# Column numbers of two chunks spread by one 256-wide matmul in a graph-and-session kernel

## Chip, cores and metric

One core of a Trainium2 chip. The metric is the device time of one execution in microseconds; before the change its median over 3 runs is 3249.11 us (3247.16 to 3253.48).

## What is computed

A recommender's forward pass (N = 12500 items, D = 128, 200000 edges sorted by row, 1024 sessions of 50 positions). Two graph layers, each a sparse product and a row norm, then a soft attention over each session's items and the scores of every session against all items:

```python
def spmm(h):
    return jax.ops.segment_sum(adj_val[:, None] * h[adj_col], adj_row, num_segments=N)
h = E; acc = E
for _ in range(2):
    h = _l2norm(spmm(h)); acc = acc + h
graph_item_embs = acc / 3
...
select = 12.0 * _l2norm(sess_emb)
scores = select @ _l2norm(graph_item_embs).T
```

## The kernel before, in words

**Tiling of the edges.** The 200000 edges are cut into groups, all in the order of the rows, so that the sums of one group fall into a window of 128 rows of the transposed accumulator accT. 6 groups stand alone at the head; then come 18 periods of 6 direct groups (8 x 128 edges each) and 3 parts (12 x 128 edges each); a tail of 320 edges ends it.

**A direct group** costs GpSimd 8 indirect gathers of 128 rows (`gather`, L620), whose indices ScalarE copies into a ring (`columns`, L1003) once the group that used that ring place has been summed; VectorE makes 8 selection matrices (`select_group`, L1308), TensorE sums 8 f32 matmuls (`sum_group`, L702, two passes each in the profile), VectorE adds the result to accT (`add_group`, L1316; `add_blocks` for parts, L1323).

**A part** isn't gathered. The whole table of item rows lies in SBUF (gnat), and the part's 1536 edges are sorted on the chip, in the period before it is used and in the first layer only, into 25 chunks of 128 slots (32 slots for each of 4 blocks of the table). `sort_pieces` (VectorE) and `sort_sums` (TensorE) do it in steps beside the units of the period: hot matrices (L1345), order (TensorE, L755), pairs, ranks (L1372, L1375), a check (L1386, L759), ninths (L1394, L1396, TensorE L764), decode (L1402 to L1419). Its last step, `sort_place` in unit 18, takes the transposed table of column numbers (TensorE, L769) out of PSUM into bcol (L1424), as f16: partition = chunk of the period, free = slot. Then sorted_groups counts up, on which TensorE, ScalarE, VectorE and SP's queue wait before they use the next period.

**A unit** is 3 or 4 chunks of a part; a part has 7 units (3, 4, 3, 4, 3, 4, 4 chunks), a period 21, a layer 378. For each, in a pipeline written out by hand:
1. `spread_columns` (TensorE, L712): for each chunk a matmul with one column of a one-hot matrix (pick16), broadcast to 128 columns, as weights and the period's bcol as moving operand. It copies the chunk's row of column numbers to all 128 partitions of bcol_ps.
2. `distances` (ScalarE, L1010) and `one_hots` (ScalarE, L1023): |number − partition|, then relu(1 − distance): the chunk's one-hot matrix.
3. `block_rows` (TensorE, L723): 4 matmuls into 4 column tiles of the array for each chunk fetch the rows, f32 in two passes.
4. `copy_rows` (ScalarE, L1017) out of PSUM; `block_selects` (VectorE, L1330) makes the selection by row and value; `block_sums` (TensorE, L735) sums them into the part's bank.

TensorE's order in `unit(u)` is: spread of u+1, block rows of u, block sums of u−1. ScalarE's is distances of u+1, copy of u, one-hots of u+1. Between the units come the direct groups (one for every 3.5 units), in the first layer the sorting steps of the next period, and in both layers the work on finished quads of 512 rows (norms, L1040, L1507; transposes, L808; in the second layer also products, L826, and splits, L1540).

**Start.** VectorE's `constants` makes the small tables; its fourth count of constants_made (L1249) is what TensorE waits for before its first group and ScalarE before its loop. `weights` (L1277) is done in the alone groups.

**End.** After the layers the sessions gather 50 rows each, and 25 score tiles of 512 columns (L950 to L952, f16) per batch of 128 sessions are made and stored.

**Buffers.** Big ones (accT, gnat, arena, temps, stages, small) are carved into tiles that live at different times; a number of small ones have a place of their own.

Of the kernel before, what the change touches and what calls it, by code (L numbers as in the profile page):

```python
# [7 lines left out]
AX = mybir.AxisListType  # L8
# [11 lines left out]
def session_graph_scores(nc, items, inputs, alias, adj_row, adj_col, adj_val, E, pos_emb,  # L20
                         w1, w2, glu1_w, glu1_b, glu2_w, scores):
    P = 128
    N, D = E.shape
# [85 lines left out]
    with ExitStack() as ctx:  # L109
# [23 lines left out]
        temps = sb("temps", [P, 4 * QR + SHARED + 3 * D])  # L133
# [14 lines left out]
        place_f = take(P)  # L148
        row_i = rowrel.bitcast(I32)

        take = carve(stages)
        bsel = take(2 * CU * W).rearrange("p (k c w) -> p k c w", k=2, c=CU)
# [6 lines left out]
        pick16 = take(P // 2).bitcast(F16)  # L159
        lane = take(1)  # L160
# [10 lines left out]
        glu_sb = take(2 * D).rearrange("p (w d) -> p w d", w=2)  # L171
        pos_sb = take(D, L)
# [33 lines left out]
        inner, erank, eslot = (sb(n, [P, EDGES]) for n in ("inner", "erank", "eslot"))  # L206
        earlier = sb("earlier", [P, BQ * BQ])
        earlier_pairs = earlier[:, :].rearrange("p (r x) -> p r x", x=BQ)
        marks = sb("marks", [P, 6 * PART])
# [7 lines left out]
        bcol = sb("bcol", [P, PERIODS * P], F16)  # L217
        idx_ring = sb("idx_ring", [P, SETS, Q], I32)
        idx_flat = idx_ring[:, :, :].rearrange("p s q -> p (s q)")

        first_i = sb("first_i", [1, NG], I32)
# [4 lines left out]
        rowm = sb("rowm", [P, BQ])  # L226
# [12 lines left out]
        posT = sb("posT", [P, L])  # L239
# [4 lines left out]
        selT = sb("selT", [P, 2, P], F16)  # L244
        beta = sb("beta", [P, L])
        sn = sb("sn", [P, 4])
# [445 lines left out]
        def _(pe):  # L692
# [143 lines left out]
            def weights():  # L836
                pe.wait_ge(constants_made, 3)
                pe.wait_ge(loaded["weights"], 16 * 6)
                tr(py[0][:, 0:L], pos_sb, ident[0:L, 0:L])
                for w in range(2):  # L840
                    last = tr(py[0][:, (w + 1) * P:(w + 2) * P], glu_sb[:, w, :], ident[:, :])
                last.then_inc(wt_ps, 1)
                pe.wait_ge(wt_sb, 1)
                mm(py[0][:, 3 * P:3 * P + L], w1_sb[:, 0, :], posT[:, :], start=True, stop=True).then_inc(wt_ps, 1)
# [337 lines left out]
        def _(dve):  # L1182
# [31 lines left out]
            link(v.tensor_copy(first_f, first_i[:, :]))  # L1214
# [21 lines left out]
            def constants():  # L1236
                dve.wait_ge(constants_made, 3)
                mark(v.memset(place_f, 0.0))
                mark(v.memset(every, 1.0))
                mark(v.memset(plus_one, 1.0))  # L1240
                mark(v.memset(all_ok[:, :], 1.0))
                mark(v.tensor_copy(pick16, ident[:, :]))
                link(v.tensor_tensor(lane_of, ident[:, :], iota[:, 0:P], ALU.mult))
                link(v.tensor_reduce(lane, lane_of, AX.X, ALU.add))
                mark(v.tensor_scalar(before, iota[:, 0:P], lane[:, 0:1], None, ALU.is_gt))
                mark(v.tensor_tensor(earlier_pairs, iota[:, 0:BQ].unsqueeze(2).broadcast_to([P, BQ, BQ]),
                                     iota[:, 0:BQ].unsqueeze(1).broadcast_to([P, BQ, BQ]), ALU.is_gt))
                link(v.tensor_scalar(minus_lane, lane, -1.0, None, ALU.mult))
                dve.sem_inc(constants_made, 1)  # L1249

            def tables():

                dve.wait_ge(loaded["last"], 16 * (GP + 2))
                link(v.tensor_tensor(span_i, last_i, first_i[:, :], ALU.subtract))
# [5 lines left out]
                link(v.tensor_scalar(span_i, first_i[:, :], QR.bit_length() - 1, None, ALU.arith_shift_right))  # L1260
# [14 lines left out]
            def weights():  # L1275
                dve.wait_ge(wt_ps, 1)
                mark(v.tensor_copy(posT[:, :], py[0][:, 0:L]))  # L1277
# [70 lines left out]
            def sort_pairs(n):  # L1348
# [6 lines left out]
                v.tensor_tensor(flat, flat, earlier[:, :].unsqueeze(1).broadcast_to([P, PART, BQ * BQ]), ALU.mult  # L1355
                                ).then_inc(sort_step, 1)
                dve.wait_ge(sort_step, sort_at(n, 9 + PART))
                v.tensor_reduce(inner[:, :], pairs.rearrange("p a r x -> p (a r) x"), AX.X, ALU.add).then_inc(sort_step, 1)
# [18 lines left out]
            def sort_slots(n):  # L1377
                dve.wait_ge(sort_step, sort_at(n, S_CODES + 2 * PART))
                v.tensor_tensor(erank[:, :], erank[:, :], inner[:, :], ALU.add).then_inc(sort_step, 1)
                dve.wait_ge(sort_step, sort_at(n, S_RANK - 4))  # L1380
                v.scalar_tensor_tensor(eslot[:, :], etile_i, float(TILE), erank[:, :], ALU.mult, ALU.add).then_inc(sort_step, 1)
                v.tensor_reduce(most_rank, erank[:, :].rearrange("p (a r) -> p a r", r=BQ), AX.X, ALU.max).then_inc(sort_step, 1)
# [359 lines left out]
```

## Time and profile before

| | |
|---|---|
| median of 3 runs | 3249.11 us (3247.16 to 3253.48) |
| the profiled execution's own time | 3247.54 us |
| its span | 3245.8 us |
| TensorE matmul busy | 2681.4 us, 83%, 36959 instructions |
| TensorE weight load busy | 2269.1 us, 70%, 36960 |
| VectorE busy | 2174.9 us, 67%, 7090 |
| ScalarE busy | 1654.8 us, 51% |
| GpSimd busy | 2065.5 us, 64% |
| mean granted TensorE clock | 0.908 of full speed |

PE is TensorE's matmul, PEld its weight load, DVE VectorE, ACT ScalarE, POOL GpSimd, SP SyncE, a name with q the sequencer of an engine. The weight load overlaps the matmul. A matmul's end is modelled and matmuls overlap, so the length of one is a latency, and start to start is what it costs. The profile is cut into stages by time: start and head to about 155 us, first layer to about 1380, turn to 1560, second layer to about 2830, then sessions and scores.

### The profile page before, as it was taken

How to read it: one execution, taken by the hardware profiler on the slowest of the kernel's cores; microseconds unless marked ns; L12 is line 12 of the kernel's file. 1: busy time of each engine (PE TensorE's matmuls, PEld its weight loads, DVE VectorE, ACT ScalarE, POOL GpSimd, SP SyncE). 2: the span in 40 equal slices, each digit the busy share in tenths (PEclk: the TensorE clock that was granted, in tenths of full speed). 3: DMA queues.
4: the chain of work that ended last, by engine and by line, in shares of the span. 5: the costliest groups of instructions: out<-in, count | busy, mean ns of one | idle time of the engine just before them, and what ended most of it. 6: DMA issues, size and time to landing. Idle time of an engine off the chain costs nothing.

```text
span 3245.8 us, 104802 instructions
## 1 busy us (share of the span) xinstructions
PE 2681.4 (83%) x36959; PEld 2269.1 (70%) x36960; DVE 2174.9 (67%) x7090; ACT 1654.8 (51%) x3593; POOL 2065.5 (64%) x2040
## 2 busy tenths in 40 slices
PE   4889888989988889895888888888888888825767
PEld 4777777778877778784677777777777777614444
DVE  5788888887888888863466666666656666525544
ACT  1455555555555545551455655665656656523444
POOL 6776666666666666664776665665656657347640
PEclk7899999998999999996799999999999999956778
DMA  7421111111111111114222222222222222159995
GB/s 136 63 51 51 46 45 49 46 46 47 45 46 49 46 47 49 48 46 125 53 71 63 59 60 61 65 62 60 59 63 62 62 65 60 46 70 95 142 154 192
DMA packets 201665, 219.59 MB, mean 68 GB/s; under 512 B 103896, under 2 KB 155186, under 8 KB 201234
## 3 DMA queue, kind: packets, MB, share of 16 engines
q0 software_dynamic: 68224, 146.21, 22.6%
q1 hardware_dynamic: 133010, 67.11, 7.5%
q8 instruction: 335, 5.49, 0.7%
q14 instruction: 96, 0.79, 0.1%
HBM read 168.30 MB, written 44.87 MB: 66 GB/s over the span
## 4 chain that ended last, share of the span: by engine, by line
PE 46%; DVE 17%; issue 14%; POOL 9%; ACT 6%; DVEq 5%; DMA 3%; SPq 0%; POOLq 0%; ACTq 0%
PE py L723 15%; PE win L735 7%; POOL arena L620 6%; PE win L702 6%; PE py L735 6%; DVE stages L1330 5%; PE pt L764 4%; ACT arena L1023 3%; DVE arena L1308 3%; POOL gnat L620 3%; PE pm L712 2%; DVE temps L1372 2%; DMA gnat<-gm_scratch,cidx 2%; PE py L702 1%; DVEq L1330 1%
## 5 line engine op out<-in xcount | busy, mean ns | idle before, releaser
L620 POOL DMA_INDIRECT arena<-in_L_rec_E,idx_ring x916 | 995.9, 1087 | 457.0 <-issue 263.3
L620 POOL DMA_INDIRECT arena<-h_scratch,idx_ring x916 | 876.6, 957 | 474.8 <-issue 303.3
L1330 DVE TENSOR_SCALAR stages<-arena,stages 128x128 f32<-128x128 f32 x2700 | 771.0, 362 | 421.6 <-PE win L735 241.2
L723 PE MATMUL py<-gnat,arena 128*32 128x128 f32 x21600 | 774.7, 283 | 87.3 <-ACT arena L1023 68.3
L723 PEld LDWEIGHTS py<-gnat,arena 128*32 128x32 f32 x21600 | 562.5, 112 | 193.0 <-ACT arena L1023 131.3
L1010 ACT ACTIVATE arena<-pm,stages 128x512 f16<-128x512 f32 (+1 forms) x756 | 484.3, 641 | 318.9 <-PE pm L712 285.2
L735 PE MATMUL win<-stages 128*128 128x128 f32 x3600 | 557.7, 298 | 61.8 <-DVE stages L1330 61.8
L1308 DVE TENSOR_SCALAR arena<-arena 128x128 f32<-128x128 f32 x1840 | 498.6, 356 | 135.6 <-issue 70.6
L735 PEld LDWEIGHTS win<-stages 128*128 128x128 f32 x3600 | 459.7, 199 | 170.0 <-DVE stages L1330 99.0
L1017 ACT COPY stages<-py 128x512 f32<-128x512 f32 (+1 forms) x756 | 407.7, 539 | 319.9 <-PE py L723 248.3
L1023 ACT ACTIVATE arena<-arena,stages 128x512 f32<-128x512 f16 (+1 forms) x756 | 512.9, 678 | 1.0 <-issue 0.9
L702 PE MATMUL win<-arena 128*128 128x128 f32 (+1 forms) x3088 | 429.2, 292 | 84.3 <-DMA arena<-h_scratch,idx_ring 34.8
L702 PEld LDWEIGHTS win<-arena 128*128 128x128 f32 (+1 forms) x3088 | 390.5, 203 | 108.7 <-issue 61.2
L1003 ACT COPY idx_ring<-arena 128x8 int32 (+1 forms) x230 | 45.0, 197 | 603.7 <-PE win L702 422.6
L735 PE MATMUL py<-stages 128*128 128x128 f32 x1800 | 271.9, 293 | 24.6 <-DVE stages L1330 23.6
L712 PE MATMUL pm<-bcol,stages 128*128 (+1 forms) x2700 | 282.1, 224 | 0.0
L735 PEld LDWEIGHTS py<-stages 128*128 128x128 f32 x1800 | 223.5, 194 | 76.1 <-DVE stages L1330 46.8
L712 PEld LDWEIGHTS pm<-bcol,stages 128*128 128x128 f16 x2700 | 222.2, 103 | 9.8 <-issue 0.8
L764 PE MATMUL pt<-small,temps 128*128 128x50 f32 x1296 | 165.6, 281 | 25.3 <-DVE small L1396 25.3
L764 PEld LDWEIGHTS pt<-small,temps 128*128 128x128 f32 x1296 | 162.3, 202 | 28.7 <-DVE small L1396 28.7
L620 POOL DMA_INDIRECT arena<-gm_scratch,cidx x100 | 96.2, 962 | 92.6 <-DMA gm_scratch<-temps 62.4
L620 POOL DMA_INDIRECT gnat<-gm_scratch,cidx x100 | 95.9, 959 | 43.9 <-issue 30.2
(213 smaller groups left out, 2298.6 us busy)
## 6 DMA issues: line engine op xcount, KB each, us to landing
scores<-stages SPq DMA_DIRECT2D x24, 768.0 KB, 21.6
arena<-in_L_rec_E,idx_ring POOLq DMA_INDIRECT x916
arena<-h_scratch,idx_ring POOLq DMA_INDIRECT x916
gm_scratch<-temps SPq DMA_DIRECT2D x48, 256.0 KB, 2.4
h_scratch<-temps SPq DMA_DIRECT2D x24, 256.0 KB
small<-in_L_rec_E SPq DMA_DIRECT2D x24, 256.0 KB
scores<-arena SPq DMA_DIRECT2D x8, 768.0 KB, 3.3
arena<-gm_scratch,cidx POOLq DMA_INDIRECT x100, 15.5
```

Of the source, the lines that this page charges most:

```text
L620: nc.gpsimd.indirect_dma_start(dst, None, src, bass.IndirectOffsetOnAxis(ap=index, axis=0)).then_inc(s, 16)
L702: last = mm(banks[bank], gath[0:parts, s, :], sel[0:parts, s, :], start=k == 0, stop=k == columns - 1)
L712: last = mm(bcol_ps[:, c * P:(c + 1) * P], pick16[:, b:b + 1].broadcast_to([P, P]), bcol[:, bass.ds(i * P, P)], start=True, stop=True)
L723: last = mm(brow_ps[at, c * D:(c + 1) * D], oh[:, c * P + j * TILE:c * P + (j + 1) * TILE], gnat_b[:, min(b % CH * LANES + j, BLK - 1), :] ...
L735: last = mm(banks[PART_BANK[u // PU]], brows[:, u % 2, c * D:(c + 1) * D], bsel[:, u % 2, c, :], start=b % CH == 0, stop=b % CH == CH - 1)
L764: last = mm(slots_ps[:, a, :, :], slot_hot[:, e % 2, c, :], recs[:, e % 2, c, :, :], start=part + c == 0, stop=part + c == BQ - 1)
L1010: nc.scalar.activation(dist[:, 0:n], bcol_ps[:, 0:n], ACT.Abs, bias=minus_lane).then_inc(dist_done, 1)
L1017: nc.scalar.copy(brows[:, u % 2, 0:n], brow_ps[:, 0:n]).then_inc(brow_ready, 1)
L1023: nc.scalar.activation(oh[:, 0:n], dist[:, 0:n], ACT.Relu, bias=plus_one[:, 0:1], scale=-1.0).then_inc(oh_ready, 1)
L1308: v.tensor_scalar(sel[:, j * Q + k, :], iota[:, 0:W], rowrel[:, bass.ds(c + k, 1)], val[:, bass.ds(c + k, 1)], ALU.is_equal, ALU.mult).the ...
L1330: v.tensor_scalar(bsel[:, u % 2, c, :], iota, brow[:, at], bval[:, at], ALU.is_equal, ALU.mult).then_inc(bsel_ready, 1)
L1372: v.tensor_tensor(block_hot[:, es, :], block_hot[:, es, :], order_ps[:, a, :].unsqueeze(1).broadcast_to([P, BQ, BLK]), ALU.mult).then_inc( ...
```

## The change

In `spread_columns` two neighbouring chunks of a unit are spread by one matmul that moves 256 columns. Its weights come from pick_two, whose column b has a one at b and at b+1; a unit's odd chunk out still uses pick16 and 128 columns. For that bcol holds each chunk's row of numbers twice: the first copy is zero for chunks that stand second in a pair, the second copy zero for the others (in_pair holds the two masks). `sort_place` writes both by a product. `constants` makes pick_two and in_pair. Besides, small buffers with a place of their own move into arena (inner, erank, eslot, earlier, marks, the ring of indices, rowm, first_i), temps (selT, beta, sn) and stages (glu_sb, pos_sb; posT takes lane_of's place), which makes room for a bcol of twice the size.

```diff
-        temps = sb("temps", [P, 4 * QR + SHARED + 3 * D])
+        temps = sb("temps", [P, 4 * QR + SHARED])
...
+        inner, erank, eslot = (take(EDGES) for _ in range(3))
+        earlier = take(BQ * BQ)
+        marks = take(6 * PART)
+        idx_flat = take(SETS * Q).bitcast(I32)
+        rowm = take(BQ)
+        first_i = take(NG, 1).bitcast(I32)
...
         take = carve(stages)
+        glu_sb = stages[:, 0:2 * D].rearrange("p (w d) -> p w d", w=2)
+        pos_sb = stages[0:L, 2 * D:3 * D]
...
+        pick_two = take(P // 2).bitcast(F16)
+        in_pair = take(2)
...
-        bcol = sb("bcol", [P, PERIODS * P], F16)
+        bcol = sb("bcol", [P, PERIODS * 2 * P], F16)
...
-        posT = sb("posT", [P, L])
+        posT = lane_of[:, 0:L]
...
-                for c, b in enumerate(chunks(u)):
-                    last = mm(bcol_ps[:, c * P:(c + 1) * P], pick16[:, b:b + 1].broadcast_to([P, P]),
-                              bcol[:, bass.ds(i * P, P)], start=True, stop=True)
+                here = chunks(u)
+                for c in range(0, len(here), 2):
+                    b, pair = here[c], here[c:c + 2]
+                    pick = pick_two if len(pair) == 2 else pick16
+                    last = mm(bcol_ps[:, c * P:(c + len(pair)) * P], pick[:, b:b + 1].broadcast_to([P, P]),
+                              bcol[:, bass.ds(i * (2 * P), len(pair) * P)], start=True, stop=True)
...
                 mark(v.tensor_copy(pick16, ident[:, :]))
+                mark(v.memset(pick_two[:, P - 1:P], 0.0))
+                mark(v.tensor_tensor(pick_two[:, 0:P - 1], ident[:, 0:P - 1], ident[:, 1:P], ALU.add))
+                link(v.memset(lane_of, 0.0))
+                odd = lane_of[:, 0:CHUNKS].rearrange("p (a c) -> p a c", c=CH)
+                for u in range(PU):
+                    for b in chunks(u)[1::2]:
+                        mark(v.memset(odd[:, :, b:b + 1], 1.0))
+                dve.wait_ge(vchain, steps[0])
+                link(v.tensor_tensor(lane_of, lane_of, ident[:, :], ALU.mult))
+                link(v.tensor_reduce(in_pair[:, 1:2], lane_of, AX.X, ALU.add))
+                mark(v.tensor_scalar(in_pair[:, 0:1], in_pair[:, 1:2], 0.0, None, ALU.is_equal))
                 link(v.tensor_tensor(lane_of, ident[:, :], iota[:, 0:P], ALU.mult))
...
                 dve.wait_ge(place_done, n + 1)
-                v.tensor_copy(bcol[:, bass.ds(n * P, P)], place_ps).then_inc(sort_step, 1)
+                v.tensor_tensor(bcol[:, bass.ds(n * (2 * P), 2 * P)].rearrange("p (x s) -> p x s", x=2),
+                                place_ps.unsqueeze(1).broadcast_to([P, 2, P]),
+                                in_pair.unsqueeze(2).broadcast_to([P, 2, P]), ALU.mult).then_inc(sort_step, 1)
```

## Rows read from the trace of the kernel before

**Rows 1.** Table by stretch of both layers; busy us (and instructions) per engine, clock, DMA
```profile
155.00:1380.00 1225.00, 1095.83 (x16333) 967.32 (x16325) 996.47 (x3115) 635.42 (x1301) 836.70 (x767) 0.95 0.19 47
...
1560.00:2830.00 1270.00, 1106.37 (x16988) 955.34 (x16991) 808.58 (x2765) 760.74 (x1687) 827.56 (x865) 0.96 0.24 61
```

**Rows 2.** Chain of waits by line, of the first layer and of the second
```profile
by line: PE py L723 13.7%; issue 13.6%; DVE stages L1330 10.3%; PE pt L764 10.0%; PE win L702 7.1%; PE py L735 7.0%; PE win L735 5.8%; DVE temps L1372 5.1%; DVE arena L1308 4.6%; DVEq L1330 2.9%; PE pm L712 2.5%; DVEq L1308 1.9%; ACT arena 
...
by line: PE py L723 22.1%; issue 12.9%; PE win L735 11.5%; PE py L735 7.8%; PE win L702 7.4%; ACT arena L1023 6.9%; DVE arena L1308 3.4%; PE pm L712 2.8%; ACT temps L1040 2.6%; PE py L702 2.4%; DVE stages L1330 1.9%; POOL arena L620 1.7%; P
```

**Rows 3.** One line's instructions: count, shortest/median/longest ns, first and last start
```profile
L712 PEld LDWEIGHTS pm<-bcol,stages x2700: 95/98/277, 85.2 to 2826.8; 128*128 128x128 f16 x193
L712 PE MATMUL pm<-bcol,stages x2700: 217/220/315, 85.3 to 2826.9; 128*128 x172, 128*128 128x128 f16 x21
...
L723 PE MATMUL py<-gnat,arena x21600: 269/273/424, 96.3 to 2830.2; 128*32 128x128 f32 x199
...
L1507 DVE TENSOR_TENSOR temps<-pt,rn x50: 424/692/693, 209.2 to 2861.3; 128x512 f32<-128x512 f32 x48, 128x256 f32<-128x256 f32 x2
```

**Rows 4.** Timeline of TensorE in a period of the first layer
```profile
1003.84 2.02 PE L702 MATMUL win<-arena 128*128 128x128 f32 x16
1005.69 0.39 PE L712 MATMUL pm<-bcol,stages 128*128 x4
1006.01 0.86 PE L723 MATMUL py<-gnat,arena 128*32 128x128 f32 x24
1006.80 1.16 PE L735 MATMUL win<-stages 128*128 128x128 f32 x8
...
1023.17 0.33 PE L712 MATMUL pm<-bcol,stages 128*128 x3
```

**Rows 5.** Timeline of TensorE in the last scores, 14 such rows in a row
```profile
3233.68 0.38 PE L952 MATMUL win<-accT,selT 128*128 128x512 f16 x1
...
3236.48 0.38 PE L950 MATMUL py<-accT,selT 128*128 128x512 f16 x1
```

**Rows 6.** Table by stretch, of L712 alone: PE busy (count), PEld busy (count), clock, DMA
```profile
155.00:1380.00 1225.00, 123.28 (x1182) 97.33 (x1182) 0.95 0.19 47
1560.00:2830.00 1270.00, 140.59 (x1347) 110.53 (x1347) 0.96 0.24 61
```

**Rows 7.** Timeline of VectorE around the cast of the column numbers
```profile
1019.95 0.27 DVE L1424 CAST bcol<-pt 128x128 f32 x1
1021.42 1.12 DVE L1330 TENSOR_SCALAR stages<-arena,stages 128x128 f32<-128x128 f32 x4 [1.20 <-PE py L735]
```

**Rows 8.** Timeline of all engines at the start
```profile
24.32 0.06 DVE L1240 MEMSET stages<- 128x1 f32 x1
...
24.43 0.30 DVE L1243 TENSOR_TENSOR stages<-ident,arena 128x128 f32<-128x128 f32 x1
...
24.76 0.29 DVE L1244 TENSOR_REDUCE stages<-stages 128x1 f32<-128x128 f32 x1
...
25.93 3.75 PE L702 MATMUL win<-arena 128*128 128x128 f32 x16 [14.31 <-DVEq L1249]
...
29.79 0.20 ACT L1003 COPY idx_ring<-arena 128x8 int32<-128x8 int32 x1 [4.36 <-PE win L702]
...
49.30 0.94 POOL L620 DMA_INDIRECT arena<-in_L_rec_E,idx_ring  x1 [0.30 <-issue]
...
56.41 0.69 DVE L1394 TENSOR_TENSOR temps<-arena,eslot 128x512 f32<-128x512 f32 x1 [2.86 <-PE pt L764]
```

**Rows 9.** Timeline of TensorE in two stretches at the lower clock level
```profile
95.69 0.64 PE L712 MATMUL pm<-bcol,stages 128*128 128x128 f16 x4
96.25 1.51 PE L723 MATMUL py<-gnat,arena 128*32 128x128 f32 x24
...
436.85 0.18 PE L759 MATMUL pt<-marks,stages 128*128 128x3 f16 x1 [3.17 <-DVE marks L1386]
437.13 3.48 PE L702 MATMUL py<-arena 128*128 128x128 f32 x16
```

More of the change, by code:

```diff
@@ L170, in session_graph_scores @@
         shared = take(SHARED)
-        glu_sb = take(2 * D).rearrange("p (w d) -> p w d", w=2)
-        pos_sb = take(D, L)
         take = carve(temps)
@@ L204, in session_graph_scores @@
         code_i, ccol_i, crow_i = (take(CHUNKS).bitcast(I32) for _ in range(3))
[L206 to L209, printed above, removed]
         most_row, most_rank, over_rank, okb, badb = (marks[:, x * PART:(x + 1) * PART] for x in range(5))
@@ L225, in session_graph_scores @@
         all_ok = sb("all_ok", [1, 1])
-        rowm = sb("rowm", [P, BQ])
         ident = sb("ident", [P, P])
@@ L243, in session_graph_scores @@
         w2_sb = sb("w2_sb", [P, 1])
-        selT = sb("selT", [P, 2, P], F16)
-        beta = sb("beta", [P, L])
-        sn = sb("sn", [P, 4])
+        take = carve(temps)
+        selT = take(P).bitcast(F16).rearrange("p (k s) -> p k s", k=2)
+        beta = take(L)
+        sn = take(4)
         win = [ps(f"win{j}") for j in range(SETS)]
@@ L843, in weights @@
                 pe.wait_ge(wt_sb, 1)
-                mm(py[0][:, 3 * P:3 * P + L], w1_sb[:, 0, :], posT[:, :], start=True, stop=True).then_inc(wt_ps, 1)
+                mm(py[0][:, 3 * P:3 * P + L], w1_sb[:, 0, :], posT, start=True, stop=True).then_inc(wt_ps, 1)
             QUAD_SLOTS = {"rows": (1, 4), "total": (2, 5), "products": (2, 5), "unit": (3, 5)}
@@ L1213, in _ @@
             dve.wait_ge(loaded["first"], 16 * (GP + 2))
-            link(v.tensor_copy(first_f, first_i[:, :]))
+            link(v.tensor_copy(first_f, first_i))
             dve.sem_inc(first_ready, 1)
@@ L1276, in weights @@
                 dve.wait_ge(wt_ps, 1)
-                mark(v.tensor_copy(posT[:, :], py[0][:, 0:L]))
+                mark(v.tensor_copy(posT, py[0][:, 0:L]))
                 link(v.tensor_copy(gluT[:, :, :], py[0][:, P:3 * P].rearrange("p (w f) -> p w f", w=2)))
@@ L1354, in sort_pairs @@
                 flat = pairs.rearrange("p a r x -> p a (r x)")
-                v.tensor_tensor(flat, flat, earlier[:, :].unsqueeze(1).broadcast_to([P, PART, BQ * BQ]), ALU.mult
+                v.tensor_tensor(flat, flat, earlier.unsqueeze(1).broadcast_to([P, PART, BQ * BQ]), ALU.mult
                                 ).then_inc(sort_step, 1)
                 dve.wait_ge(sort_step, sort_at(n, 9 + PART))
-                v.tensor_reduce(inner[:, :], pairs.rearrange("p a r x -> p (a r) x"), AX.X, ALU.add).then_inc(sort_step, 1)
+                v.tensor_reduce(inner, pairs.rearrange("p a r x -> p (a r) x"), AX.X, ALU.add).then_inc(sort_step, 1)
             def sort_codes(n):
@@ L1378, in sort_slots @@
                 dve.wait_ge(sort_step, sort_at(n, S_CODES + 2 * PART))
[L1379 removed]
+                v.tensor_tensor(erank, erank, inner, ALU.add).then_inc(sort_step, 1)
                 dve.wait_ge(sort_step, sort_at(n, S_RANK - 4))
[L1381 to L1382 removed]
+                v.scalar_tensor_tensor(eslot, etile_i, float(TILE), erank, ALU.mult, ALU.add).then_inc(sort_step, 1)
+                v.tensor_reduce(most_rank, erank.rearrange("p (a r) -> p a r", r=BQ), AX.X, ALU.max).then_inc(sort_step, 1)
                 dve.wait_ge(sort_step, sort_at(n, S_RANK - 2))
```

9 lines of the change are left out of this document (4 added, 5 removed).

## The prediction

> **What bounds the kernel now.** I read the table by stage first, and the chain of waits by stage beside it. The two propagation layers take 1225 and 1270 us of 3245.8 [rows 1]; TensorE's matmul is busy in 89% and 87% of them, VectorE in 81% and 64%. The chain [rows 2] says how these shares combine: in the first layer it goes through TensorE's lines (L723, L764, L702, L735, L712) for 46% of the time and through VectorE's (L1330, L1372, L1308 and their sequencer steps) for a quarter; in the second TensorE's listed lines have 54%, with ScalarE's one-hots (L1023) next. In both layers the line that the change rewrites, L712, is on the chain for only 2.5% of 1225 us and 2.8% of 1270 us: 30.6 + 35.6 = 66 us. That is the whole sum that can be argued about directly.
>
> **The spread, counted.** A part's 25 chunks fall into units of 3, 4, 3, 4, 3, 4 and 4. A unit of 4 becomes two 256-wide matmuls, one of 3 a 256-wide and a 128-wide. Per part 25 instructions become 14, over 3 parts, 18 periods and 2 layers 2700 [rows 3] become 1512. So 1188 matmuls and 1188 weight loads go, 1188 pairs stay, and every column still streams.
>
> What is one removed pair of instructions worth? One L712 matmul lasts 220 ns in the profile [rows 3], but that is its latency. What counts is start to start: a group of four covers 0.39 us [rows 4], so (0.39 − 0.22)/3 = 0.056 us each. A 128x512 f16 matmul starts every (3236.48 − 3233.68)/13 = 0.2154 us [rows 5]. The line through both is 0.415 ns a column and about 2.9 ns an instruction; it puts a 256-wide one at 0.109 us. Two narrow ones cost 0.112, so a pair saves 2.9 ns, and 1188 of them 3.4 us. The weight loads themselves, 98 ns each [rows 3], give nothing: the four in a row start every 0.056 us although each lasts 98 ns, so they lie under the matmuls.
>
> On the chain this line has 66 us of the (1182 + 1347) x 0.056 = 142 us that its starts take in the two layers [rows 2, 6], 0.47. Saving on the chain: 3.4 x 0.47 = **1.6 us**. Bounds: 0 if ScalarE and VectorE pace the unit anyway, 3.4 if every group is critical. ScalarE's distances (L1010) wait for the last spread matmul: before, 3 x 0.056 + 0.220 = 0.388 us after the first start; after, 0.109 + 0.220 + 0.053 = 0.382. No new wait comes from that side.
>
> **The table of column numbers.** Once a period the cast of 128x128 out of PSUM (L1424, 0.27 us [rows 7]) becomes a product of 128x256. The nearest row is a two-input 128x256 product from PSUM, 0.424 us, the least of L1507 [rows 3]. So +0.15 us, 18 times, 2.8 us of VectorE. I cost it at nothing. Behind the cast of 1019.95 VectorE waits 1.20 us for TensorE [rows 7], and the first spread that reads the new table starts at 1023.17 [rows 4], 2.95 us after the cast ended. TensorE's transpose (L769), which feeds the cast, comes as before. All engines and SP's queue, which wait for the period's sorting, therefore see it in time. If that cover were gone it would cost 2.8 us; a gain I exclude, as no work goes from VectorE.
>
> **The start.** VectorE gets 17 more instructions before its fourth count of the constants, for which TensorE and ScalarE wait: a sum, a product and a reduction, each about the 0.33 us from the product at 24.43 to the reduction at 24.76 [rows 8]; a comparison and the memset of lane_of, some 0.1 each; 12 small memsets, between 0.03 us (half overlapped) and 0.10 each around the 0.06 that one lasts. Together 1.6 to 2.4 us; I take 1.9, with the 0.06. TensorE's first group, which now starts at 25.93 by that very release (14.31 us of waiting), starts 1.9 us later. I cost this at nothing as well: the group's sum lets ScalarE write the indices of the fourth group at 29.79, while GpSimd comes to their first gather, its 25th, at 49.30: 19.5 us of slack. VectorE, which enters its sorting 1.9 us later, next stands 2.86 us before 56.41, waiting for TensorE [rows 8], and more after it. If all this cover were gone: 1.9 us.
>
> **Tables rehoused.** No instruction, shape or queue changes; indices and row numbers come from another address. The GLU weights and positions land in stages, which the first selections (L1330) of period 0 only overwrite once VectorE has copied the transposes out. Nothing; what hides it is that these loads and their order stay as they are.
>
> **Sum.** 3247.54 for the profiled execution (span 3245.8), minus 1.6, is 3245.9. The median of the three runs is 1.6 higher, 3249.1: minus 1.6 gives **3247.5**. About 0.2%, 6.5 us, is what a measurement of this kernel can tell from no change, so I forecast none.
>
> **A rule that speaks otherwise.** The rows say that a load is hidden at 0.056 us a matmul. The Trainium skill (TensorE: Matmul & The Clock Gate, Back-to-back issue gap) gives for streams of load and matmul in real kernels some 81 ns at N=128 and 131 ns at N=512, and an isolated gap of N/2.4 + 2.5 ns. By its first figures, interpolated, a pair would save 64 ns, an estimate of 76 us in all and 36 on the chain; by its second, 3.0 us in all. The trace here follows the second.
>
> **Rivals.**
> (a) *The loads pace the spread.* Each removed load would give back up to its 98 ns: 1188 x 0.098 x 0.47 = 55 us, time **3194**. For it: weight loads are busy 967 of the first layer's 1225 us [rows 1]. Against it: 0.056 us from start to start. The Trainium skill (TensorE: Matmul & The Clock Gate, Back-to-back issue gap), with its 81 ns, is a milder form of it.
> (b) *The switch to the column tiles is timed from the last matmul's start.* Block rows (L723) begin after the last spread matmul: a group of four from 1005.69 to 1006.01, 0.32 us [rows 4], of which 3 x 0.056 are pitches, so 0.15 behind the last start. If that 0.15 stayed with a last matmul of 256 columns, the 432 units of four would each gain 0.053: 23 us, on the chain 10.8, time 3247.5 − 10.8 = **3236.7**. Against it: in a stretch at the lower clock level, where a stream of 0.053 takes 0.107, the same switch takes 95.69 to 96.25 less 3 x 0.107, 0.24 us [rows 9]; it grows by 0.09, more than the one stream, so it has clocked work of the array in it and no fixed time. And leaving L723, whose pass streams 0.053 us longer (273 against 220 ns [rows 3]), the start of L735 comes 0.20 behind the last L723 start (1006.01 + 0.86 − 0.27 to 1006.80): both are the stream plus 0.095. The Trainium skill (TensorEngine Tiling (Array Packing), Key Properties) says that changing the tiling mode drains TensorE; by that the sum stays.
> (c) *Slower: the clock falls more often.* In the first layer TensorE stands 3.17 us before L759 while VectorE sorts; behind that the granted clock is at the lower of its two levels, and a direct group (L702) covers 3.48 us where another covers 2.02 [rows 4, 9]. A fall of that kind costs 1.5 us, and a VectorE that comes 0.15 us later, or TensorE groups in another rhythm, might bring more of them. One more in every second of the 17 later periods is 9 x 1.5 = 13.5 us: **3261**. It decides from six more falls (9 us less the 1.6 saved, over the 6.5). For it: mean clock 0.95 in this layer [rows 1]. Against it: the wait before L759 is made by other instructions, and the added product lies in another stretch of the period.
> (d) *The covers don't hold.* 2.8 + 1.9 us: 3247.5 + 4.7 = **3252.2**, still no change.
> (e) *The change doesn't do what it says,* because the pair ends in two passes: a 256-wide f16 matmul in one pass has a 512-wide one for a neighbour, which starts every 0.2154 us [rows 5]. Its time would be 3249.
>
> **How the numbers follow.** Forecast and (d) and (e) together 0.81, of which (d) 0.09 and (e) 0.01; (a) 0.03; (b) 0.07; (c) 0.09. Of the 0.81 I let 0.05 fall below and 0.04 above the 0.2% bound, as the three runs alone spread over 6.3 us. Faster 0.03 + 0.07 + 0.05 = 0.15, slower 0.09 + 0.04 = 0.13, same 0.72. The range takes in the whole of the forecast's own bounds (3245.7, all 3.4 us of TensorE saved, to 3252.2) with the runs' spread, and reaches to near (b) and towards (c), of which, with (a), some 0.17 stays outside: 3239 to 3257.
>
> **What would show it.** L712 with 1512 matmuls, of which 1188 last about 0.273 us; a pair's two starts 0.109 us apart; block rows of a unit of four 0.31 us behind its first spread (0.26 if (b) holds); L1424's successor at 0.42 us with idle time behind it; TensorE's first group at about 27.8; the 25th gather still at 49.3; mean clock of both layers within 0.01. It is wrong if the layers' length moves by more than some 3 us each, above all with the same counts and another clock, or if start to start of the wide matmuls isn't near 0.109.

## The result and the profile after

The changed kernel takes **3357.15 us** (median of 4 runs, 3346.38 to 3359.84), where the kernel before takes 3248.82 on the same chip (4 runs, 3247.16 to 3253.48): a ratio of 1.0325, with a 95% interval of 1.0303 to 1.0347. It is slower by 3.3%, 108 us between the medians, where no change was forecast. The profiled execution has a span of 3344.4 us against 3245.8, so 98.6 us are to be found. Times here and below are medians of runs in the chip's faster state: one run of a_128_then_0, 3359.20 us at a clock of 0.796, was in the slower state and is left out, and the state of the three kernels with a single run isn't known.

The heads of the profile page and its lines on the queues that carry instructions, after:

```profile
span 3344.4 us, 102443 instructions
...
PE 2712.0 (81%) x35771; PEld 2224.0 (66%) x35772; DVE 2180.5 (65%) x7107; ACT 1657.1 (50%) x3593; POOL 2051.8 (61%) x2040
...
q8 instruction: 349, 5.72, 0.7%
q14 instruction: 172, 1.41, 0.1%
```

The last two lines before:

```profile
q8 instruction: 335, 5.49, 0.7%
q14 instruction: 96, 0.79, 0.1%
```

1188 matmuls and 1188 weight loads are gone (36959 − 35771) and VectorE has its 17 more. TensorE's matmul is busy 31 us longer with fewer instructions, VectorE 5.6 and ScalarE 2.3 us longer, GpSimd 13.7 us shorter; that is no load that makes 98.6 us. The kernel is longer and emptier. The table by stretch, of the windows of [rows 1], says the same, with the clock in it:

```profile
155.00:1380.00 1225.00, 1059.52 (x14838) 903.68 (x14837) 938.39 (x2930) 597.28 (x1223) 774.57 (x721) 0.92 0.18 45
1560.00:2830.00 1270.00, 1066.53 (x15136) 879.84 (x15137) 771.31 (x2637) 704.07 (x1579) 826.70 (x864) 0.92 0.25 65
```

All engines do less in the same 1225 us, and the mean granted clock is 0.92 where it was 0.95 and 0.96. These windows are no longer the same work. The loops themselves give better marks: TensorE executes one hint instruction (BRANCH_PREFETCH_HINT) at the head of each turn of its period loop (L892 before, L898 after), and one compare-and-branch at its end, which jumps back to the head. Source view of that line, first layer and then second, kernel before:

```profile
L892 PEldq BRANCH_PREFETCH_HINT  x16: 36/45/55, 168.9 to 1335.9; - x16
L892 PEldq COMPARE_BRANCH  x16: 103/474/509, 247.1 to 1413.4; - x16
...
L892 PEldq BRANCH_PREFETCH_HINT  x16: 41/45/50, 1625.6 to 2692.0; - x16
L892 PEldq COMPARE_BRANCH  x16: 99/479/494, 1700.5 to 2757.2; - x16
```

The same line of the kernel after:

```profile
L898 PEldq BRANCH_PREFETCH_HINT  x16: 41/48/55, 167.0 to 1410.4; - x16
L898 PEldq COMPARE_BRANCH  x16: 103/3332/3811, 245.3 to 1489.7; - x16
...
L898 PEldq BRANCH_PREFETCH_HINT  x16: 40/45/50, 1700.2 to 2794.0; - x16
L898 PEldq COMPARE_BRANCH  x16: 99/2114/2704, 1775.8 to 2861.0; - x16
```

Two things stand here. From first head to sixteenth, 15 periods, the first layer grew from 1167.0 to 1243.4 us, **5.1 us a period**, and the second from 1066.4 to 1093.8, **1.8 us a period**. And the branch that closes the loop, which took 0.47 us, takes 3.3 and 2.1. Its 32 passes sum to 14.0 us before and 75.8 after: **+61.7 us**. Nothing in the change names that branch.

Over these 15 periods of each layer, the table by stretch of the kernel after has mean granted clocks of 0.92 and 0.95 (the third number from the end):

```profile
167.00:1410.00 1243.00, 1075.85 (x15078) 918.22 (x15069) 949.82 (x2964) 605.42 (x1238) 784.20 (x728) 0.92 0.18 45
1700.00:2794.00 1094.00, 938.03 (x13756) 781.56 (x13747) 697.50 (x2367) 641.34 (x1438) 704.12 (x736) 0.95 0.24 61
```

The same 15 periods of the kernel before have 0.95 and 0.96.

What TensorE does at such a back edge, timeline, kernel after:

```profile
1074.26 1.16 PE L741 MATMUL py<-stages 128*128 128x128 f32 x8
...
1078.91 1.04 PE L705 MATMUL win<-arena 128*128 128x128 f32 x7 [3.49 <-issue]
1080.82 2.29 PE L705 MATMUL win<-arena 128*128 128x128 f32 x9 [0.87 <-issue]
1082.90 0.63 PE L718 MATMUL pm<-bcol,stages 128*128 x2
```

And the same place in the kernel before:

```profile
1024.80 1.16 PE L735 MATMUL py<-stages 128*128 128x128 f32 x8
1026.23 2.05 PE L702 MATMUL win<-arena 128*128 128x128 f32 x16 [0.27 <-issue]
```

"<-issue" says that nothing that the profile shows was waited for, no semaphore and no transfer of data. Before, the 16 matmuls of the group follow 0.27 us behind. After, TensorE stands 3.49 us, issues 7, stands another 0.87, and issues the other 9 at half the pace: 2.29 us for 9, where 16 took 2.05. The records of queue 8, packets of 16384 bytes of instructions, show what is late. Before, the branch starts at 1024.4, and a packet starts 2.5 us ahead of it, at 1021.84; the next, at 1025.60, is no longer waited for. After, the branch starts at 1073.8, and a packet only 1.0 us behind it, at 1074.84; the next starts at 1078.57. Each takes 0.96 us, the branch ends at 1077.2, 1.4 us behind the end of the first, and the second wait ends at 1080.8, 1.3 us behind the end of the second.

The clock follows the stall. Table by stretch behind the same back edge, kernel after:

```profile
1076.00:1080.00 4.00, 1.04 (x7) 0.86 (x7) 1.62 (x7) 0.00 (x0) 0.94 (x1) 1.00 0.40 104
1080.00:1084.00 4.00, 3.18 (x23) 2.67 (x27) 1.00 (x4) 0.62 (x2) 0.00 (x0) 0.52 0.02 4
1084.00:1088.00 4.00, 3.22 (x30) 2.45 (x22) 0.75 (x3) 1.19 (x3) 2.84 (x3) 0.63 0.12 33
1088.00:1092.00 4.00, 3.60 (x69) 2.91 (x70) 4.00 (x15) 3.04 (x7) 3.17 (x3) 1.00 0.20 49
```

The granted clock is at its upper level (2.4 GHz) while TensorE stands, at the lower (1.2 GHz) for most of the 8 us from 1080 on, and back by 1088.

Waits of TensorE and its weight loads, by line, kernel after and then kernel before:

```profile
PE win L705 <- issue: 88.0, 40, 3.6
...
PEld win L705 <- issue: 141.4, 55, 16.1
```

```profile
PE win L702 <- issue: 23.5, 29, 1.4
...
PEld win L702 <- issue: 61.2, 40, 14.7
```

The weight loads' wait at this line grew by 80.2 us. 1.4 is the later start and 61.7 the branch. The second wait stands behind the same instruction, the seventh matmul, in all 15 passes of the first layer; TensorE is idle there for 0.03 to 1.69 us, and its weight loads for 12.3 us in all. The two stretches of 15 periods grew by 76.4 + 27.4 = 103.8 us, and the rest of the program shrank by 5.2. Branch and second wait take 74 of the 103.8; some 30 us are left by subtraction: in the first layer a period's 5.1 us are 2.9 of branch, 0.8 of second wait and about 1.4 more, in the second its 1.8 us are 1.2 of branch and 0.6 more. The lower clock behind the stall is what the trace has for this rest: the time at 1.2 GHz grew from 112.6 to 191.2 us in the first layer's 15 periods and from 75.1 to 102.4 in the second's. What it cost was not measured by itself.

**The lines that the prediction named.** Source view of the spread and of the table's product, kernel after:

```profile
L718 PE MATMUL pm<-bcol,stages x1512: 219/273/422, 83.8 to 2923.9; 128*128 x168, 128*128 128x256 f16 x21
...
L1441 DVE TENSOR_TENSOR bcol<-pt,stages x18: 405/412/419, 83.0 to 1485.0; 128x256 f32 x16, 128x256 f16<-128x256 f32 x2
```

Timelines around them: a unit of four on TensorE, the product on VectorE, and the start.

```profile
1023.35 0.38 PE L718 MATMUL pm<-bcol,stages 128*128 x2
1023.66 0.86 PE L729 MATMUL py<-gnat,arena 128*32 128x128 f32 x24
```

```profile
1069.41 0.41 DVE L1441 TENSOR_TENSOR bcol<-pt,stages 128x256 f32 x1
1070.88 1.12 DVE L1347 TENSOR_SCALAR stages<-arena,stages 128x128 f32<-128x128 f32 x4 [1.06 <-PE py L741]
```

```profile
27.53 3.75 PE L705 MATMUL win<-arena 128*128 128x128 f32 x16 [15.71 <-DVEq L1266]
...
31.38 0.20 ACT L1009 COPY arena<-arena 128x8 int32<-128x8 int32 x1 [5.89 <-PE win L705]
```

1512 matmuls with a median of 273 ns. Two cover 0.38 us, so they start 0.38 − 0.273 = 0.11 us apart. Block rows start 0.31 us behind the first spread. The product lasts 0.41 us with 1.06 us of idle time behind it, and TensorE starts at 27.53.

### The profile page after: what moved, and what is told of

Read it like the earlier page. It is cut to its first block, busy times and chain, and to the rows that moved or that the text cites. A ratio compares the mean times of both kernels' runs of the same rounds, so it can differ in the third digit from the quotient of the medians.

```text
span 3344.4 us, 102443 instructions
## 1 busy us (share of the span) xinstructions
PE 2712.0 (81%) x35771; PEld 2224.0 (66%) x35772; DVE 2180.5 (65%) x7107; ACT 1657.1 (50%) x3593; POOL 2051.8 (61%) x2040
## 4 chain that ended last, share of the span: by engine, by line
PE 44%; DVE 18%; issue 15%; POOL 10%; ACT 5%; DVEq 5%; DMA 3%; SPq 0%; POOLq 0%; ACTq 0%
PE py L729 14%; POOL arena L623 7%; PE win L705 7%; PE win L741 7%; PE py L741 6%; DVE stages L1347 5%; PE pt L770 4%; DVE arena L1325 3%; ACT arena L1029 3%; POOL gnat L623 3%; PE pm L718 2%; DVE temps L1389 2%; DMA gnat<-gm_scratch,cidx 1%; DVEq L1347 1%; ACT temps L1046 1%
## 5 line engine op out<-in xcount | busy, mean ns | idle before, releaser
L623 POOL DMA_INDIRECT arena<-in_L_rec_E,arena x916 | 982.3, 1072 | 545.0 <-ACT arena L1009 281.4
L623 POOL DMA_INDIRECT arena<-h_scratch,arena x916 | 876.3, 957 | 497.8 <-issue 304.7
L741 PE MATMUL win<-stages 128*128 128x128 f32 x3600 | 547.5, 294 | 62.3 <-DVE stages L1347 62.3
L705 PE MATMUL win<-arena 128*128 128x128 f32 (+1 forms) x3088 | 459.6, 304 | 159.0 <-issue 88.0
L741 PEld LDWEIGHTS win<-stages 128*128 128x128 f32 x3600 | 450.4, 195 | 168.1 <-DVE stages L1347 103.1
L705 PEld LDWEIGHTS win<-arena 128*128 128x128 f32 (+1 forms) x3088 | 415.3, 213 | 186.8 <-issue 141.4
L1009 ACT COPY arena<-arena 128x8 int32 (+1 forms) x230 | 45.1, 198 | 712.1 <-PE win L705 528.3
L718 PEld LDWEIGHTS pm<-bcol,stages 128*128 128x128 f16 x1512 | 155.3, 106 | 11.2 <-issue 0.8
```

Source lines behind the costliest of these rows:

```text
L623: nc.gpsimd.indirect_dma_start(dst, None, src, bass.IndirectOffsetOnAxis(ap=index, axis=0)).then_inc(s, 16)
L705: last = mm(banks[bank], gath[0:parts, s, :], sel[0:parts, s, :], start=k == 0, stop=k == columns - 1)
L718: last = mm(bcol_ps[:, c * P:(c + len(pair)) * P], pick[:, b:b + 1].broadcast_to([P, P]), bcol[:, bass.ds(i * (2 * P), len(pair) * P)], st ...
L741: last = mm(banks[PART_BANK[u // PU]], brows[:, u % 2, c * D:(c + 1) * D], bsel[:, u % 2, c, :], start=b % CH == 0, stop=b % CH == CH - 1)
```

## The experiments

**Theory P (placement).** TensorE's instructions are fetched in blocks of 16 KB, the packets of q8. 34 pairs fewer stand ahead of the first loop (68 instructions) and 33 fewer in its body (66), so the loop-closing branch moved some 134 instructions towards the front of the program. It now stands early in its block, and the loop head, to which it jumps, is fetched too late; before, it stood late in its block. The time depends on where branch and head stand, not on what the wide matmul does.

**Rival W (the work).** The wide matmul, the doubled table, the product or the rehoused tables slow TensorE or upset the clock, and the long branch is how that shows.

**Rival Q.** The second instruction queue (q14) has 172 packets where it had 96, and crowds the fetch.

The placements are set by an argument of the loop, which puts TensorE's head at a chosen slot (place) of a block of 256 instructions, with s0 for the first layer and s1 for the second:

```diff
-with nc.Fori(1, PERIODS - 1, engines=(pe.engine,), hint_back_edge=True) as i:
+with nc.Fori(1, PERIODS - 1, engines=(pe.engine,), hint_back_edge=True,
+             head_slot={pe.engine: (s0, s1)[layer]}) as i:
```

The runs; "branch" is the median of L898's (L892's, L895's) compare-and-branch in either layer, "sum" that of all its passes, "packets" those of q8. The medians of the runs with placed heads include the one pass on entering. A ratio is to the kernel before on the same chip.

| run | time, us (runs) | ratio | branch, layer 1 / 2, us | sum, us | packets |
|---|---|---|---|---|---|
| before | 3248.82 (4) | 1 | 0.47 / 0.48 | 14.0 | 335 |
| after | 3357.15 (4) | 1.0325 [1.0303, 1.0347] | 3.33 / 2.11 | 75.8 | 349 |
| e1_narrow_only | 3241.76 (8) | 0.999 [0.9979, 1.0001] | 0.47 / 0.47 | 15.8 | 335 |
| a_slot0 | 3263.58 (3) | 1.0062 [1.0026, 1.0098] | 2.56 / 0.24 | 43.4 | 198 |
| a_slot128 | 3285.38 (2) | 1.012 [1.0091, 1.015] | 0.48 / 2.33 | 36.1 | 335 |
| b_slot128 | 3317.91 (2) | 1.022 [1.0191, 1.025] | 3.74 / 1.24 | 72.8 | 350 |
| a_128_then_0 | 3230.64 (11) | 0.9972 [0.9958, 0.9985] | 0.47 / 0.24 | 14.3 | 198 |
| b_64_then_0 | 3234.63 (12) | 0.9988 [0.9975, 1.0] | 0.42 / 0.24 | 11.0 | 199 |
| a_64_then_64 | 3233.12 (1) | | 0.85 / 0.24 | 21.9 | 197 |
| a_32_then_96 | 3303.16 (1) | | 1.12 / 2.60 | 65.4 | 334 |
| b_no_hint | 3375.11 (1) | | 3.61 / 3.76 | 110.4 | 363 |
| e1_64_then_0 | 3234.6 (12) | 0.9972 [0.9957, 0.9987] | 0.39 / 0.24 | 10.6 | 199 |
| a_128_then_0_again | 3227.59 (11) | 0.9951 [0.9936, 0.9965] | 0.48 / 0.24 | 14.6 | 198 |
| b_64_then_0_again | 3238.25 (12) | 0.998 [0.9967, 0.9994] | 0.40 / 0.24 | 11.1 | 199 |

**e1_narrow_only: the whole change but the wide matmul.** Table, product, constants and rehoused tables as changed; the spread reads its half of the doubled table in 128-wide steps.

```diff
-for c in range(0, len(here), 2):
-    b, pair = here[c], here[c:c + 2]
-    pick = pick_two if len(pair) == 2 else pick16
-    last = mm(bcol_ps[:, c * P:(c + len(pair)) * P], pick[:, b:b + 1].broadcast_to([P, P]),
-              bcol[:, bass.ds(i * (2 * P), len(pair) * P)], start=True, stop=True)
+for c, b in enumerate(chunks(u)):
+    last = mm(bcol_ps[:, c * P:(c + 1) * P], pick16[:, b:b + 1].broadcast_to([P, P]),
+              bcol[:, bass.ds(i * (2 * P) + c % 2 * P, P)], start=True, stop=True)
```

> All of the change (doubled table, product, constants, rehoused buffers) but the spread stays at 128 columns, 2700 matmuls; the second of a pair reads the second copy. Theory (fetch): the change's cost sits in TensorE's loop branch, whose 32 passes take 75.8 us in the changed kernel against 14.0 before, because TensorE's program has another length; here that program is the one before, so the branch is back at about 0.48 us a pass and the time within 5 us of 3249. Rival (buffers): rehoming or the wider product costs the time, so it stays near 3350.

Measured 3241.76 against 3243.6: 0.999. With the old number of TensorE matmuls the branch is back at 0.47 us in both layers, although q14 has its 172 packets. Source view of the loop line, both layers in one:

```profile
L895 PEldq COMPARE_BRANCH  x32: 99/474/1677, 245.7 to 2761.8; - x32
```

Rival Q falls. So does the part of W that lies in the table: 18 products, the constants and the moved tables cost nothing that can be measured. What is left is the wide matmul, or the 134 instructions that it takes away.

**a_slot0 and a_slot128: the changed kernel with its loop heads placed.** Heads at slots 0 and 0, and at 128 and 128.

> The changed kernel with the head of TensorE's two period loops placed at slot 0 of a 256-instruction fetch block, nothing else. Theory (fetch): the pass of the loop branch changes from 3.4 us (first layer) and about 2.2 us (second), in one of the slots tried down to 0.5 us, and the time with it by up to 100 us. Rival (the wide matmuls themselves slow the units): branch and time stay within 10 us of 3350 at any slot.

> As a_slot0 with slot 128. Theory (fetch): another branch time than at slot 0 or in the changed kernel. Rival (wide matmuls): no difference.

Not one instruction of the body differs from the changed kernel. Source view of the loop line in a_slot0, first and second layer (the placed head adds one pass, on entering, to each):

```profile
L898 PEldq COMPARE_BRANCH  x17: 103/2556/2952, 168.3 to 1447.5; - x17
...
L898 PEldq COMPARE_BRANCH  x17: 96/237/554, 1657.9 to 2783.3; - x17
```

And in a_slot128:

```profile
L898 PEldq COMPARE_BRANCH  x17: 103/478/504, 167.5 to 1412.6; - x17
...
L898 PEldq COMPARE_BRANCH  x17: 99/2331/2737, 1626.3 to 2800.0; - x17
```

Against the kernel before on the same chip, 20 and 42 us of the loss are left where the changed kernel lost 108, and each run has one good layer, not the same one. W can't say why. The good layers differ too: 0.48 us in one, 0.24 in the other, and where it is 0.24 the q8 line of the page has 198 packets and not 335:

```profile
q8 instruction: 198, 3.24, 0.4%
```

So there are two ways for a pass to be short: the head is fetched in time, or the loop isn't fetched at all. In a_slot0 no packet of q8 starts between 1717.7 and 2785.3 us, while the second layer's loop turns. The second layer's body is some 1930 to 1975 executed instructions of TensorE after the change. The Trainium skill (Runtime: NRT & Kernel Launch, Instruction fetch mechanics) gives TensorE room for 2048 instructions, in blocks of 256 that are 16 KiB each, and says that a taken branch whose target isn't at hand forces a fetch that execution waits for. The size of the packets and the wait behind the branch agree with it. Its sentence that prefetch is purely sequential, with no instruction cache that profits from locality, doesn't agree: a second layer with 137 packets fewer is a loop that is read again without being fetched.

**b_slot128: the kernel before, heads at 128 and 128.**

> The kernel before with the loop heads at slot 128. Theory (fetch): the kernel before can be made slower in the same way without any wide matmul, if 128 is a bad slot for its longer body; else it stays at 3249. Rival (wide matmuls): stays at 3249 at every slot.

This is the test from the other side. The unchanged, narrow kernel, moved, loses 2.2%, with the same signs: source view of the first layer, and the page's line on q8:

```profile
L892 PEldq COMPARE_BRANCH  x17: 102/3737/3934, 167.2 to 1475.3; - x17
```

```profile
q8 instruction: 350, 5.73, 0.7%
```

Its mean clock is 0.903 (0.908 as it was). The same slots for the head, 128, are good for the changed kernel's first layer (0.48) and the worst seen for the narrow one (3.74): bodies of about 2126 and 2191 instructions, by the counts in the traces, put the branch at (128 + 2126) mod 256 = 206 and at (128 + 2191) mod 256 = 15. The slot of the head alone doesn't decide; that of the branch goes with the time.

**a_128_then_0 and b_64_then_0: both kernels with good placements.** Heads at (128, 0) and (64, 0), chosen by that reading.

> The changed kernel with TensorE's loop heads at slot 128 in the first layer and slot 0 in the second, the better of the two tried for each. Theory (the branch stands late enough in its block in the first loop; the second loop's body fits the instruction memory): branch 0.48 us and 0.24 us a pass, first layer as before, second 8 us shorter than before: about 8 us under the kernel before. Rival (a placement of one loop spoils the other, or the wide matmul costs something by itself): over the kernel before.

> The kernel before (128-wide matmuls) with loop heads at slot 64 and slot 0. Theory: the first loop's branch then stands some 207 slots into its block, 0.48 us; the second loop's body is about 2041 instructions as the trace counts them with both quads taken, so at slot 0 it is at the edge of 8 blocks: if it fits, 0.24 us a pass and about 8 us gained, so that placement and not the wide matmul makes the gain; if it doesn't, its branch is among the first slots of a ninth block, 3.5 us or more a pass and about 60 us lost. Rival (branch time has nothing to do with its slot): 0.48 in both.

3230.64 and 3234.63, 0.9972 and 0.9988 of the kernel before. Both layers of both are short now, but for one pass: the one on entering a_128_then_0's second layer takes 3.1 us.

```profile
L898 PEldq COMPARE_BRANCH  x17: 96/237/3116, 1630.6 to 2758.0; - x17
```

With the branch at 0.47 and 0.24 us the wide kernel has its clock back; table by stretch of a_128_then_0 over its own 15 periods of each layer (168 to 1340, and 1634 to 2700):

```profile
168.00:1340.00 1172.00, 1045.82 (x15038) 895.45 (x15034) 950.67 (x2960) 602.68 (x1235) 791.02 (x728) 0.95 0.18 48
1634.00:2700.00 1066.00, 930.09 (x13816) 775.21 (x13818) 698.09 (x2368) 643.96 (x1442) 707.13 (x738) 0.96 0.23 61
```

0.95 and 0.96 are the clocks of the kernel before. So the lower clock of the changed kernel was a consequence of the late branch, not of the wide matmul.

**a_64_then_64 and a_32_then_96: where the edges are.**

> The changed kernel with loop heads at slots 64 and 64. Theory: in the first layer the branch stands some 142 slots into its block, between the 78 (2.5 us) and 206 (0.48 us) seen: about 1 us a pass; in the second the body, 64 + 1975 slots, still fits 8 blocks: 0.24 us. Rival (only slot 0 or 128 is good): 2 us or more in the second.

> The changed kernel with loop heads at slots 32 and 96. Theory: first layer, branch some 110 slots into its block: 1.5 to 2 us a pass; second, 96 + 1975 goes over 8 blocks by some 23 slots: no longer resident, 3 us or more in passes with few quads. Rival (residency has no such edge): second layer between 0.24 and 2.4.

The second layer of the two, source view, and the page's lines on q8:

```profile
L898 PEldq COMPARE_BRANCH  x17: 96/237/317, 1633.7 to 2754.9; - x17
```

```profile
L898 PEldq COMPARE_BRANCH  x17: 99/2600/3604, 1638.5 to 2826.4; - x17
```

```profile
q8 instruction: 197, 3.23, 0.4%
```

```profile
q8 instruction: 334, 5.47, 0.7%
```

64 + 1975 = 2039 stays, 96 + 1975 = 2071 doesn't (and 0 + 2041 stays in b_64_then_0): the edge lies between 2041 and 2071. The 2048 instructions of the Trainium skill (Runtime: NRT & Kernel Launch, Instruction fetch mechanics) lie between the two. In the first layer, which never stays, the branch gets shorter the later it stands in its block. Slots of the branch and medians, in order: 15, 3.74 us (b_slot128); 78, 2.56 (a_slot0); 110, 1.12, from 0.5 to 2.8 (a_32); 142, 0.85, from 0.5 to 2.8 (a_64); 206, 0.48 (a_slot128). These slots are estimates, from body lengths counted in the traces, since most periods skip a part. Where the second layer doesn't stay, its passes have the same order, at other levels: about 23, 2.60 (a_32); 55, 2.33 (a_slot128); 121, 1.24 (b_slot128).

The records of q8 say what the slot stands for: how early the packet starts. In all 14 traces, each of the 124 passes with the hint that took over 0.6 us ended 2.3 to 3.0 us, 2.5 in the median, behind the start of a packet; in each pass under 0.6 us in which the loop is fetched, a packet had started 1.8 us or more ahead of the branch. So a pass costs what is missing of some 2.5 us of lead. In the changed kernel's first layer the packet starts 0.7 to 1.4 us *behind* the branch, in every pass.

**b_no_hint: the kernel before without the hint at its back edge.**

```diff
-with nc.Fori(1, PERIODS - 1, engines=(pe.engine,), hint_back_edge=True) as i:
+with nc.Fori(1, PERIODS - 1, engines=(pe.engine,)) as i:
```

> The kernel before without the prefetch hint of TensorE's two period loops. Theory (a late fetch of the loop head is the cost): without the hint every pass waits for a fetch, some 3 to 4 us in both layers wherever the branch stands, about 100 us in all, as in the changed kernel's first layer or worse. Rival (the hint does nothing, the pass has another cause): 0.48 us as before.

Source view of the loop line, both layers in one:

```profile
L892 PEldq COMPARE_BRANCH  x32: 86/3652/4140, 246.9 to 2893.8; - x32
```

3375.11 us, with a clock of 0.892. A branch that nothing prepares costs 3.65 us; in the first layer its packet starts 0.9 to 1.6 us behind the branch. The changed kernel, with 3.33 and a packet as late, pays nearly that whole price although it has the hint: the fetch for the head did not start ahead of an early branch.

**e1_64_then_0, a_128_then_0_again, b_64_then_0_again: what is the wide matmul worth?** The three have branches nearly alike, and ran on one chip with 11 or 12 executions each.

> All of the change but the wide matmul (e1_narrow_only), loop heads at slots 64 and 0, so that its branches cost what they cost in b_64_then_0. Theory: equal to b_64_then_0 within 2 us (doubled table, product, constants and rehousing cost nothing that shows). Rival (they cost the 4.7 us of the uncovered case): 5 us over it.

> a_128_then_0 beside e1_64_then_0 on one chip, branches alike in both: the difference is the wide matmul alone. Theory: 1 to 4 us under it (1188 removed matmuls at 2.9 ns, 3.4 us, of which half was put on the chain). Rival (each removed pair frees its weight load, 55 us): far under it. Against the kernel before: about 8 us less, as the first time.

> b_64_then_0 again beside the other two. Theory: 3 to 7 us under the kernel before, from the second layer alone, whose branch passes go from 0.48 to 0.24 us and whose body isn't fetched again; 1 to 4 us over a_128_then_0. Rival (the first measurement was noise): equal to the kernel before.

3234.6 (narrow spread, doubled table), 3227.59 (all of the change) and 3238.25 (kernel before). All of the change is 7.0 us under the narrow spread and 10.7 under the kernel before here, and 4.0 under it between a_128_then_0 and b_64_then_0. As these runs were made on one chip, they can also be compared directly: the mean of all of the change lies 5.4 us (95%: 0.8 to 10.0) under that of the narrow spread. It does so although its branches sum to 14.6 us and theirs to 10.6 and 11.1: the pass on entering its second layer took 3.3 us this time. That the wide matmul is no loss is shown, and its gain over the narrow spread is clear of noise, if narrowly, in this one pairing; the size, 4 to 11 us by medians, is open, since kernels of different length can't have all of their branches and heads in the same places. The changed kernel with heads at (128, 0) was faster than the kernel before as given, twice: 0.9972 and 0.9951.

Some forecasts of these runs missed. The gain against e1 was put at 1 to 4 us and came at 7.0; e1_64_then_0 was to equal b_64_then_0_again within 2 us and is 3.7 under it; a_128_then_0_again was to be some 8 us under the kernel before and is 18. None of this touches the branch, whose times came within the forecasts but for a_32_then_96: 1.12 us in the first layer (forecast 1.5 to 2) and 2.60 in the second (3 or more).

**Where the two kernels as given stand.** The second wait of the changed kernel's first layer tells the slot of its head: TensorE executes the same 23 instructions from the head to that wait, in all 15 passes, and then waits for the next packet. So the head stands at about 256 − 23 = 233, and the branch at (233 + 2126) mod 256 = 55. 68 instructions more ahead of it put the head of the kernel before at 45 and its branch at (45 + 2191) mod 256 = 188, an estimate that rests on the counts. In the first layer's row 188 belongs to the short passes, as measured (0.47), and 55 between 3.74 (15) and 2.56 (78), as measured (3.33). The head's slot has a cost of its own: near the end of its block it needs the next packet at once, which is the second wait.

**What stays open.** The changed kernel padded back to its old length was not tried. In the second layer of the changed kernel every third pass or so takes only 0.4 to 0.5 us, each after one of the longer periods of 1975 instructions; there the last packet starts 4.5 to 5.5 us ahead of the branch, in the other passes it starts between 0.5 us ahead of it and 0.3 behind. Why it starts early in one and late in the other was not looked into.

## Why the prediction was wrong

**The step that failed** is the one that counted the spread. It took 1188 pairs of instructions as engine time, 2.9 ns each, and costed what else their removal does at nothing: no sentence of it has the program's length, the loop's back edge or the place of the branch in a fetched block. With this goes the sentence "No instruction, shape or queue changes", which was true of the tables and was in effect taken for the program. In its place the runs show +61.7 us of branch, some 12 us of a second late packet and some 30 us more, left by subtraction, for which the lower clock behind the stalls is the candidate that the trace shows, against a forecast of −1.6. The kernel before with its head moved (+2.2%), the changed kernel with good slots (−0.3% and −0.5%) and the change without its wide matmul (0.999) show from three sides that placement makes the loss; that the 134 instructions moved the branch is inferred from their count, and agrees with the head's slot as read from the second wait. The profile of before already held the warning: 32 passes of 0.47 us, 335 packets of 16 KB for 32 periods of some 2000 instructions, a term that no step of the sum touched. That the loss would come out of it, and this large, could not be read from that profile.

Point by point:

- *Start to start of a wide matmul, 0.109:* 0.11 by the 0.38 us that two cover, and its 0.273 us latency as forecast. Held.
- *Saving on the path, 1.6 us, bounds 0 to 3.4:* with the branches short 4, 7 and 11 us. The sign held; the size is open, and the upper bound looks too low.
- *The product, +0.15 us each, hidden:* 0.41 for the cast's 0.27, with 1.06 us idle behind it where 1.20 stood [rows 7]. Held, and e1 confirms that all of this costs nothing.
- *The start, 1.9 us later, hidden:* TensorE's first group is at 27.53 where it was at 25.93 [rows 8], 1.6 later; ScalarE's indices at 31.38 are far ahead of the fourth group's gathers. Held, within the 1.6 to 2.4 stated; 1.9 was 0.3 too much.
- *(a) the loads pace the spread, −55 us:* no run came near it.
- *(b) the switch is timed from the start:* block rows at 0.31 behind the first spread and not 0.26. False.
- *(c) the clock falls more often, 3261:* the symptom came and the mechanism didn't. The mean clock of the first layer fell by 0.03, but behind the loop head (L702, now L705) and not behind L759, and because of a stall for instructions, not of VectorE's or another rhythm. Its price for one fall, 1.5 us, was near the 1.4 that a period of the first layer lost beside its waits; placed well, the same kernel has 0.95 and 0.96 again.
- *(d) the covers don't hold:* e1, which keeps both costs, is at 0.999. *(e) two passes:* two wide matmuls start 0.11 us apart, not 0.2154. Neither came.
- *What would make it wrong:* layers that move by over 3 us each (15 of their periods moved by 76 and 27) with the same counts and another clock. That is what came, but the range, 3239 to 3257, had no room for it: every bound in it was a bound on work of the engines.

## What to carry to other kernels

Before costing an edit that adds or removes instructions inside or ahead of a long hardware loop, look at how long the loop's compare-and-branch takes on the engine's queue and how many 16 KB instruction packets there are: here 0.47 us a pass and 335 packets said that the loop is fetched anew on every turn, so that a moved branch was a risk of its own. If a small edit moves the time by a per cent or more and the engines' work is unchanged, look for "issue" waits at the loop head first, and compare the two kernels with the branch in like places before judging the edit. Where head slot and body can be made to fit the engine's room, as in the second layer here, the branch is 0.24 us from the second turn on, and the loop is not fetched again.

## What the runs showed of the hardware

- A loop-closing branch of TensorE took 0.24 us where the loop stayed on the engine (197 to 199 packets in the whole run), 0.39 to 0.48 with the hint and the branch at about slot 206 of its block, 0.85 to 2.6 between about 142 and 78, 3.7 at about 15, and 3.65 without the hint (medians; slots estimated from counts).
- A pass that waited ended some 2.5 us (2.3 to 3.0) behind the start of an instruction packet; where a packet had started at least 1.8 us ahead of the branch, the pass took under 0.6 us.
- The whole effect is larger than the branch: 61.7 us of branch came with 98.6 of span. A second packet is late too (0.03 to 1.69 us behind the head's first 23 instructions), and TensorE, having stood 3.49 us, runs most of the next 8 us at 1.2 GHz.
- The kernel with 2376 of 104,802 instructions removed (and 17 added) was 3.3% slower; with its loop heads placed it was 0.3 to 0.5% faster than the kernel before.
- The loops of the other engines are as they were: VectorE's loop branch takes a median of 69 ns before and after (L1616, L1635).
